# One of five count products of each attention unit made by ACT and POOL instead of DVE

### What does this kernel compute?

```python
e = leaky_relu(h_att[src] @ a1 + h_att[dst] @ a2, SLOPE)
exp_e = exp(e - max(e))
denom = segment_sum(exp_e, dst)
alpha = exp_e / (denom[dst] + 1e-09)
h_neigh = segment_sum((features @ W1_w + W1_b)[src] * alpha, dst)
out = leaky_relu(features + h_neigh + (features * h_neigh) @ W2_w + W2_b, SLOPE)
```

### What was edited?

The fifth block of each unit leaves DVE. ACT makes the larger of the two gates in two operations of 128x630, a ReLU of the target gate minus the source gate into one tile (`above`) and an addition of the source gate into one of two buffers (`larger`). POOL multiplies that with the counts in place. DVE keeps four blocks. PE waits for POOL ahead of a unit's fifth block. ACT's other work of the stage (scaling the message rows, copying out finished chunks, one exponential) is put between those units. One private semaphore of DVE gives way to a shared one.

```diff
@@ -1994,6 +1994,9 @@
             total = tmp("total", [P, CQ])
             sloped = tmp("sloped", [Q, CB, D])
             steep = tmp("steep", [Q, CB, D])
+            s1_minus = tmp("s1_minus", [P, NB])
+            above = n_exp[:, :, :].rearrange("p k n -> p (k n)")
+            larger = n_sp[:, :, :]
             y = x1[0:Q, :, :]
 
             x_in = sem("x_node_in")
@@ -2025,7 +2028,6 @@
             gm = sem("gm")
             linked_done = sem("linked_done")
             turned = sem("turned")
-            top_here = sem("top_here")
             spread = sem("spread")
             parts_done = sem("parts_done")
             gates_done = sem("gates_done")
@@ -2034,6 +2036,8 @@
             eps_made = sem("eps_made")
             c_here = sems("c_here", CR)
             w_done = sem("w_done")
+            larger_done = sem("larger_done")
+            pool_w_done = sem("pool_w_done")
             a_used = sem("a_used")
             raw_done = sem("raw_done")
             den_done = sem("den_done")
@@ -2052,12 +2056,13 @@
             PARTS = [slice(0, NC - 2), slice(NC - 2, NC - 1), slice(NC - 1, NC)]
             KEPT = NC - 2
             HOPS = 3
+            BY_DVE = HG - 1
             TOP_AT = NB - EARLY - HOPS
             FROM = TOP_AT + 3
             AVERAGE_AT = {FROM: 0, FROM + 1: 1, FROM + 2: 2, FROM + 4: 3}
             MIX_AT = {FROM + 1: 0, FROM + 2: 1, FROM + 3: 2, FROM + 5: 3}
             FINISH_AT = {FROM + 2: 0, FROM + 3: 1, FROM + 4: 2, FROM + 6: 3}
-            GM_S1, GM_MAX, GM_EPS = 4, 12, 15
+            GM_S1, GM_MAX, GM_EPS = 4, 12, 16
 
             def rows_of(k):
                 return slice(PARTS[k].start * CB, PARTS[k].stop * CB)
@@ -2123,6 +2128,12 @@
                     xs = x1[0:Q, c * CB:(c + 1) * CB, :]
                     nc.gpsimd.tensor_tensor(xs, xs, c2_b[0:Q, :].unsqueeze(1).to_broadcast([Q, CB, D]),
                                             ALU.add).then_inc(x_c2, 1)
+                for n in range(len(UNITS)):
+                    pool.wait_ge(larger_done, 2 * n + 2)
+                    pool.wait_ge(c_here[n % CR], (n // CR + 1) * 16)
+                    counts_here = c_in[:, n % CR, :, BY_DVE, :]
+                    nc.gpsimd.tensor_tensor(counts_here, larger[:, n % 2, :].rearrange("p (t n) -> p t n", n=Q),
+                                            counts_here, ALU.mult).then_inc(pool_w_done, 1)
 
             @block.tensor
             def _(pe):
@@ -2232,7 +2243,10 @@
                     if h == 0 and c >= 2:
                         pe.wait_ge(raw_done, c - 1)
                     for k in range(HG):
-                        pe.wait_ge(w_done, n * HG + k + 1)
+                        if k < BY_DVE:
+                            pe.wait_ge(w_done, n * BY_DVE + k + 1)
+                        else:
+                            pe.wait_ge(pool_w_done, n + 1)
                         for b in range(CB):
                             mm = nc.tensor.matmul(num(c, b, D + 1), c_in[:, n % CR, b, k, :], msg_sb[:, h * HG + k, 0:D + 1],
                                                   start=h == 0 and k == 0 and b % 3 == 0, stop=h == HB - 1 and k == HG - 1,
@@ -2256,6 +2270,19 @@
                 def gate_chunk(c):
                     nc.scalar.activation(gates[:, c * CQ:(c + 1) * CQ], s2_b[:, c * CQ:(c + 1) * CQ], ACT.Exp,
                                          bias=s2_bias[:, 0:1], scale=SLOPE - 1.0).then_inc(gates_done, 1)
+
+                def larger_of(n):
+
+                    c, h = UNITS[n]
+                    b = h * HG + BY_DVE
+                    act.wait_ge(gates_done, c + 1)
+                    need(act, larger_done, 2 * n)
+                    nc.scalar.activation(above, gates[:, c * CQ:(c + 1) * CQ], ACT.Relu,
+                                         bias=s1_minus[:, b:b + 1]).then_inc(larger_done, 1)
+                    act.wait_ge(larger_done, 2 * n + 1)
+                    need(act, pool_w_done, n - 1)
+                    nc.scalar.activation(larger[:, n % 2, :], above, ACT.Identity,
+                                         bias=s1_gate[:, b:b + 1]).then_inc(larger_done, 1)
 
                 def keep(c):
                     act.wait_ge(a_used, (c + 1) * HB)
@@ -2314,18 +2341,24 @@
                                      scale=SLOPE).then_inc(parts_done, 1)
                 gate_chunk(0)
                 act.wait_ge(parts_done, 2)
-                for b in range(NB):
-                    nc.scalar.activation(msg_sb[:, b, 0:D + 1], msg_sb[:, b, 0:D + 1], ACT.Copy,
-                                         scale=s1_part[:, b:b + 1]).then_inc(msg_scaled, 1)
+                nc.scalar.activation(s1_minus[:], s1_gate[:], ACT.Copy, scale=-1.0).then_inc(parts_done, 1)
+                act.wait_ge(parts_done, 3)
+                for h in range(HB):
+                    for b in range(h * HG, (h + 1) * HG):
+                        nc.scalar.activation(msg_sb[:, b, 0:D + 1], msg_sb[:, b, 0:D + 1], ACT.Copy,
+                                             scale=s1_part[:, b:b + 1]).then_inc(msg_scaled, 1)
+                    larger_of(h)
                 for c in range(1, NC):
                     gate_chunk(c)
-                for c in range(KEPT):
-                    keep(c)
-                act.wait_ge(s2_cols, 1)
-                act.wait_ge(gm, GM_EPS)
-                nc.scalar.activation(eps_raw[:], ps_d[0:Q, 1, 256:256 + NB], ACT.Exp, bias=eps_bias[0:Q, 0:1],
-                                     scale=-1.0).then_inc(eps_made, 1)
-                for n in range(FROM, len(UNITS)):
+                for n in range(HB, len(UNITS)):
+                    larger_of(n)
+                    if n % HB == 2 and n // HB <= KEPT:
+                        keep(n // HB - 1)
+                    if n == TOP_AT + 2:
+                        act.wait_ge(s2_cols, 1)
+                        act.wait_ge(gm, GM_EPS)
+                        nc.scalar.activation(eps_raw[:], ps_d[0:Q, 1, 256:256 + NB], ACT.Exp, bias=eps_bias[0:Q, 0:1],
+                                             scale=-1.0).then_inc(eps_made, 1)
                     if n - 1 in MIX_AT:
                         slope(MIX_AT[n - 1])
                     if n in AVERAGE_AT:
@@ -2410,7 +2443,7 @@
                     if h == 0:
                         dve.wait_ge(gates_done, c + 1)
                     dve.wait_ge(c_here[n % CR], (n // CR + 1) * 16)
-                    for k in range(HG):
+                    for k in range(BY_DVE):
                         counts_here = c_in[:, n % CR, :, k, :]
                         nc.vector.scalar_tensor_tensor(counts_here,
                                                        gates[:, c * CQ:(c + 1) * CQ].rearrange("p (t n) -> p t n", n=Q),
@@ -2432,8 +2465,7 @@
 
                 def guard_bias():
                     dve.wait_ge(spread, 2)
-                    nc.vector.tensor_copy(top_e[:], ps_v[:, 1, 0:1]).then_inc(top_here, 1)
-                    dve.wait_ge(top_here, 1)
+                    link(nc.vector.tensor_copy(top_e[:], ps_v[:, 1, 0:1]))
                     link(nc.vector.scalar_tensor_tensor(top_bent[:], top_e[:], SLOPE, top_e[:], ALU.mult, ALU.max))
                     link(nc.vector.tensor_tensor(eps_bias[:], top_bent[:], eps_part[:], ALU.add))
                     assert done[0] == GM_EPS
```

### What does the profiler show before the change?

The page is one execution under the profiler, slowest core; times in us unless marked ns, Lnnn a source line. Parts: engine busy times, 40 slices in busy tenths (PEclk is TensorE's granted clock), DMA queues, the critical chain, the costliest instruction groups (busy, mean ns, idle before and its releaser), DMA issues. The chain is left out here.

```text
span 1479.1 us, 27942 instructions
## 1 busy us (share of the span) xinstructions
PE 1208.4 (82%) x9032; PEld 974.3 (66%) x9123; DVE 1227.8 (83%) x2317; ACT 840.5 (57%) x2091; POOL 818.6 (55%) x845
## 2 busy tenths in 40 slices
PE   5778758688999679998799999999775658698895
PEld 4444436367887457777678777777665445598895
DVE  8798776568999679998789999999774278799986
ACT  1556654477888778788878888877640121300021
POOL 4277777777777777777777777777670010000000
PEclk8689897899999999999899999999997576699997
DMA  7233332267987579996889789888964472368651
GB/s 252 73 84 92 108 87 77 82 184 215 238 243 216 162 216 276 256 237 192 243 239 253 209 244 264 224 228 242 249 174 122 116 243 55 103 210 298 238 181 44
DMA packets 246481, 276.34 MB, mean 187 GB/s; under 512 B 35121, under 2 KB 194255, under 8 KB 242996
## 3 DMA queue, kind: packets, MB, share of 16 engines
q1 hardware_dynamic: 196944, 183.66, 42.3%
q10 hardware_dynamic: 23524, 37.35, 11.4%
q0 software_dynamic: 25856, 53.42, 11.1%
HBM read 163.13 MB, written 111.20 MB: 185 GB/s over the span
## 5 line engine op out<-in xcount | busy, mean ns | idle before, releaser
L1866 POOL DMA_INDIRECT edge_rows<-x_rows,pos x808 | 790.7, 979 | 291.0 <-issue 227.2
L1216 PEld LDWEIGHTS ps_d<-back_one,back 128*128 128x128 f32 x2070 | 263.9, 202 | 88.8 <-issue 64.4
L1216 PE MATMUL ps_d<-back_one,back 128*128 128x128 f32 x2070 | 274.8, 288 | 31.6 <-DVE agg_t L1689 30.4
L1380 ACT ACTIVATE h_edge<-ps_wh,w_col 128x128 f32<-128x128 f32 x808 | 230.1, 367 | 122.4 <-PE ps_wh L1172 113.7
L1179 PE MATMUL ps_wh<-wf,filt 128*128 128x128 f32 x1616 | 234.8, 290 | 1.6 <-DVE filt L1491 1.6
L1165 PE MATMUL ps_v<-f_t,wf 128*128 128x512 f32 x400 | 223.0, 641 | 0.0
L1495 DVE TENSOR_TENSOR x_rows<-ps_wh,h_edge 128x512 f32<-128x512 f32 x202 | 138.3, 685 | 99.3 <-DMA edge_rows<-x_rows,pos 43.4
L1179 PEld LDWEIGHTS ps_wh<-wf,filt 128*128 128x128 f32 x1616 | 205.7, 199 | 3.5 <-DVE filt L1491 3.4
L1011 PE MATMUL ps_wh<-yard 128*128 128x150 bf16 x1575 | 139.7, 235 | 65.8 <-DVE yard L1001 37.7
L1523 DVE TENSOR_TENSOR back_one<-back_lo,ps_d 128x384 f32<-128x384 f32 (+6 forms) x309 | 184.4, 597 | 6.9
L1011 PEld LDWEIGHTS ps_wh<-yard 128*128 128x128 bf16 x1575 | 110.0, 100 | 110.5 <-DVE yard L1001 80.1
(11 more groups left out here) (330 smaller groups left out, 1333.0 us busy)
## 6 DMA issues: line engine op xcount, KB each, us to landing
c_tab<-yard SPq DMA_DIRECT2D x25, 1575.0 KB
c_in<-c_tab SPq DMA_DIRECT2D x25, 1575.0 KB, 6.7
dst_bc<-dst ACTq DMA_DIRECT2D x99, 252.0 KB
back<-edge_rows SPq DMA_DIRECT2D x42, 516.0 KB
edge_rows<-x_rows,pos POOLq DMA_INDIRECT x808
back<-edge_rows SPq DMA_DIRECT2D x50, 258.0 KB
back<-edge_rows SPq DMA_DIRECT2D x55, 193.5 KB
m_tab<-yard SPq DMA_DIRECT2D x25, 393.8 KB
```

Source lines behind the costliest of these rows:

```text
L1216: mm = nc.tensor.matmul(acc(c), back[:, n % BR, k0 + t, 0:D], back_one[:, m % 2, o + t, :], start=t == 0, stop=t == k1 - k0 - 1, skip_grou ...
L1380: copy = nc.scalar.activation(h_edge[:, j, q, :], ps_wh[:, bank, 1, q * D:(q + 1) * D], ACT.Copy, scale=w_col[:, t(q)])
L1866: return pool.indirect_dma_start(table[s], bass.IndirectOffsetOnAxis(places_here, 0), rows, None)
```

### How long did it take before?

| what | value |
|---|---|
| time, median of 3 runs | 1480.1 us (1479.39 to 1482.97) |
| the profiled execution's own time | 1481.05 us |
| its span in the trace | 1479.1 us |
| busy over the span: PE / DVE / ACT / POOL | 82% / 83% / 57% / 55% |
| L2415, DVE, 125 operations (gate, maximum, count) | 836 to 876 ns, from 1277.7 to 1451.0 us |
| L2400, DVE, 25 operations (masked maximum) | 3430 to 3442 ns |
| DVE busy from 1300 to 1320 us / 1340 to 1360 us | 20.00 / 20.00 us |
| PE busy on L2237 from 1340 to 1360 us / 1360 to 1380 us | 15.41 / 16.12 us |

### What did the forecast say?

DVE was taken to bound the first 15 units, PE the rest. A unit of 3.14 + 3.35 + 1.5 = 8.0 us instead of 7.28 loses about 10.8 us over 15 units, nothing after: 1491 us, range 1469 to 1508.

### What happened to the run time?

Change in run time: +0.83%.

The changed kernel takes 1492.7 us (median of 11 runs, 1488.53 to 1500.98) against 1480.1 us for the kernel before on the same chips (median of 11 runs, 1473.99 to 1489.18). The ratio is 1.0083, 95% interval 1.0056 to 1.0109: slower by 0.8%, some 12 us.

A forecast was written before the change was run, and what follows sets the result against it.

The forecast's parts named there:

- The main cause: First 15 attention units: POOL's product and DVE's two-SBUF-input operations exclude each other; a unit takes 8.0 us instead of 7.28, losing about 10.8.
- The saving: First 15 units: dropping one of five weight operations, taken alone, saves DVE 0.79 us a unit, 11.8 us.
- The hold of one product: First 15 units: each POOL product should hold DVE up for all its 1.5 us.
- The products that POOL makes ahead of their units: Within the first 15 units: POOL may run up to three units ahead, costing up to 4.5 us more.
- Nothing added after unit 15: After unit 15: DVE at 3.14 + 1.5 = 4.6 us stays under PE's 5.5, so nothing is added.
- The way to the other side: Masked maximum does not exclude POOL: DVE keeps the 11.8 us, about 1468.5 us; faster by over 0.3% had chance 0.17.
- ACT's two operations and the longer relay: Attention units: ACT at about 1.6 us and POOL at 1.53 a unit, counts early; neither should be waited for by itself.

### Why was the prediction right, and which of its terms missed?

The forecast was 1491 us, slower with a chance of 0.75, and the time is 1492.7. The attention works in 25 units. In each, weights are made for five blocks, one DVE operation of about 0.79 us for each in the kernel before, and PE takes 50 matmuls. In the first 15 units DVE also does a masked maximum of 3.4 us and has no gap. The traces of the two kernels lose 9.7 us in those 15 units and 3.8 us behind them. The forecast had 10.8 and nothing, so that the sum came so close is in part luck.

**The main cause, forecast and shown.** POOL's product and DVE's operations exclude each other, so the time that POOL works is taken from DVE, which sets the pace of the first 15 attention units. In the changed kernel 17 products hold DVE in that stretch, for 1.25 us or a little more each and 21.5 us in all, against 11.8 us that DVE saves by dropping a block. The difference is the 9.7 us by which the stretch grew, from 109.3 to 119.0 us. With the product cut to 8 columns, and everything else kept, the kernel took 1464.96 us, a ratio to the kernel before of 0.9919 where the full change has 1.0083. With a product of 630 columns that nothing needs run on POOL, while DVE kept all its work, the kernel lost 1.1% (ratio 1.0112, 20.2 us between the medians) although neither PE nor DVE waited for its result.

**It was in the trace of before.** In the kernel before, one two-input addition of DVE had taken 1.63 us instead of 0.81 while POOL was adding, and one POOL addition 2.12 us instead of 1.53. A single doubled row among five was the warning; the busy shares, 55% for POOL and 57% for ACT, gave none. The Trainium skill, SBUF — State Buffer, section Who interferes with whom, states that a DVE instruction with two SBUF inputs contends with a GpSimd instruction that reads SBUF, and that the contention is an exclusive lock. The traces agree that they contend: DVE was held for 1.25, 0.97 and 0.45 us by products that last 1.52, 1.24 and 0.72 us alone.

**The saving.** The forecast took 0.79 us off each of 15 units, 11.8 us, and the shortest units of the changed kernel, in which no product holds DVE, take 6.50 us instead of 7.29. With the product shrunk to 8 columns the stretch took 98.7 us, 10.6 less than before; DVE waited some 1.0 us for counts there, which it never did before.

**The hold of one product, mis-sized.** The step was that each POOL product should hold DVE for all its 1.5 us. It holds it for 1.25. The missing part is nearly the same at every size, about 0.27 us less than the duration by itself (1.52 to 1.25, 1.24 to 0.97, 0.72 to 0.45). So 15 holds of 1.5 us were forecast, 22.5 us, and 17 came, 21.5 us in all. The products that POOL makes ahead of their units were named as up to 4.5 us more, outside the sum; three came, two of them within the stretch and the third on the first weights behind it. Fewer and longer holds in the forecast against more and shorter ones in the kernel: that the two totals agree to 1 us is luck.

**Nothing added after unit 15, wrong.** The forecast held that from unit 15 on DVE, at 4.6 us a unit with the hold, stays under PE's 5.5, so that nothing is added. From unit 15 to the end the changed kernel takes 95.9 us instead of 92.1. PE's part of the timeline there, first of the kernel before and then of the changed one, and windows of the changed kernel (in the windows: stretch, its length, PE busy, granted clock, share of the DMA engines, GB/s):

```profile
1388.05 5.74 PE L2237 MATMUL ps_wh<-loan,c_in 128*126 128x129 f32 x50 [1.61 <-DVE c_in L2415]
...
1398.53 4.67 PE L2251 MATMUL ps_wh<-loan,c_in 128*126 128x129 f32 x40 [0.69 <-DVE c_in L2448]
1405.58 7.41 PE L2251 MATMUL ps_wh<-loan,c_in 128*126 128x129 f32 x50 [2.38 <-DVE c_in L2448]
```

```profile
1398.00:1405.50 7.50, 4.67 (x40) 1.00 0.52 186
1405.50:1409.00 3.50, 3.42 (x20) 0.66 1.00 396
1409.00:1413.00 4.00, 4.00 (x33) 0.87 0.02 7
1413.00:1419.00 6.00, 6.00 (x53) 1.00 0.78 269
```

A product for a later unit holds the first weights of unit 15, so PE starts 2.2 us behind them, not 1.0, after 2.38 us of idling. Its 50 matmuls then take 7.41 us instead of 5.74, as the granted clock falls from 1.00 to 0.66 (2.4 GHz for part of the stretch and 1.2 for the rest). Near the end two products in a row hold DVE around the weights of unit 23, and PE waits 0.5 us more. That is 1.2 + 1.7 + 0.5 = 3.4 of the 3.8 us. What the comparison of two averages left out is the single hold that falls where PE has nothing in hand. When POOL was used only from unit 15 on, 2.1 us were lost there, and 2.5 us ahead of it to products made ahead.

**The way to the other side, closed.** The forecast named one mechanism that would have made the kernel faster: if the masked maximum did not exclude POOL, the products would slip in under it and the time be 1468.5 us, 11.6 under the kernel before. In the traces a product that starts under the maximum ends about 1.4 us behind the maximum's end (nine times out of nine), and not 1.5 us behind its own start; and a maximum that began just behind a product took 4.76 us instead of 3.43. The size of the gain was right, though: with the product at 8 columns the kernel took 11.4 us less than the kernel before on the same chip.

**ACT's two operations and the longer relay** from ACT over POOL to PE were forecast to be waited for by nobody. With POOL's product at 8 columns they were all there, and the kernel was 0.8% faster than the one before.

### What carries over to other kernels?

Before an elementwise operation goes from DVE to POOL to relieve DVE, look in the trace for a DVE operation of the same form that ran beside POOL work, and compare its longest duration with its median. Where DVE has no gaps and its operations read two SBUF tensors, the move costs DVE most of the duration of the POOL operation and saves that of the DVE one; here 1.25 us a product against 0.79 us a block, a loss. An unused engine is free only if it shares nothing with the one that sets the pace, and work that runs ahead on it is charged to the stretch in which it runs, not the one that it is for.

### What did the runs show of the hardware?

- A product of 630 columns on POOL takes 1.52 us, one of 252 takes 0.72, one of 8 takes 0.20, and one whose two inputs are the same tile 1.24 us (each the shortest of its line). DVE's weight operations follow one another every 0.79 us (five in 3.93) and do two arithmetic steps. The Trainium skill, GPSIMD Engine Reference, section Engine selection, puts two-input elementwise operations at about twice VectorE's time on GpSimd; 1.52 against 0.79 us agrees.
- A DVE operation need not have two inputs to be held. In the changed kernel a copy of five elements a partition, SBUF to SBUF, took 1.15 us beside a product, where its usual time is 0.17. The aggregations of the layer norm's statistics (BATCH_NORM_AGGREGATE) that ran beside the same product were not held:

```profile
1459.46 1.06 DVE L1938 BATCH_NORM_STATS2 st<-room 126x6 f32<-126x128 f32 x5
...
1460.56 0.45 DVE L1942 BATCH_NORM_AGGREGATE mv<-st 126x2 f32<-126x6 f32 x5
1460.64 1.53 POOL L2135 TENSOR_TENSOR c_in<-n_sp,c_in 128x630 f32<-128x630 f32 x1 [8.58 <-ACT n_sp L2284]
...
1461.04 1.15 DVE L1945 COPY ln_mean<-mv 126x5 f32<-126x5 f32 x1
...
1462.11 0.15 DVE L1946 TENSOR_SCALAR ln_var<-mv 126x5 f32<-126x5 f32 x1
```

- The copy ends as the product does, at about 1462.2 us. With the product cut to 252 columns the same copy took 0.35 us and again ended with it. Whether a POOL operation that only writes SBUF holds DVE too was not tried.
- A pause of PE of 2.38 us was followed by 50 matmuls in 7.41 us, at a granted clock of 0.66 and 0.87; in the kernel before pauses of 1.5 us were followed by the usual 5.77. It does not always happen: with POOL used from unit 15 on, a pause of 2.77 us was once followed by 5.77 us and once by 7.44. That the pause is what brought the clock down was not tried by itself.
